# Full-array matrix products written as pairs of 64-column tiles, with the order of steps redrawn, in a two-block audio tower

## The diff under test

A new helper, two_tiles, writes a full-array product as two products: the left half of the weights' columns to partitions 0 to 63 of PSUM, the right half to 64 to 127, both with the whole moving operand. It is used for every full-array product of 128 weight columns and 360 moving columns in the steps mean, var, q, k, s, wo, b2, cb, rk, vw, aw, ab, kk, bon and ro. The transposes of the probabilities (step t) stay full-array products. The list of steps is another one throughout.

```diff
 TABLE = """
-tok.0:01 mean.0:0 tok.0:2 mean.0:1 var.0:0 tok.0:3 mean.0:2 var.0:1 mean.0:3 var.0:2 mean.1:0 var.0:3 mean.1:1 var.1:0
+tok.0:01 mean.0:01 var.0:0 tok.0:23 var.0:1 mean.0:23 mean.1:0 var.0:2 mean.1:1 var.1:0 var.0:3 var.1:1 mean.1:2 q.0:0
...
+            def two_tiles(o, l, r, start=True, stop=True):
+
+                for j in range(2):
+                    last = mm(o[64 * j:64 * j + 64], l[:, 64 * j:64 * j + 64], r, start=start, stop=stop)
+                return last
+
...
-                    mm(bank(c, 0), k("cent"), a(c, src)).then_inc(sem["ln_xc"], 1)
+                    two_tiles(bank(c, 0), k("cent"), a(c, src)).then_inc(sem["ln_xc"], 1)
...
-                    mm(bank(c, 0), k("wq"), a(c, N_))
-                    mm(bank(c, 1), k("wqr"), a(c, N_)).then_inc(sem["q_mm"], 1)
+                    two_tiles(bank(c, 0), k("wq"), a(c, N_))
+                    two_tiles(bank(c, 1), k("wqr"), a(c, N_)).then_inc(sem["q_mm"], 1)
...
-                    mm(bank(c, 0).rearrange("q (h t) -> q h t", t=T), identb,
-                       maskb.unsqueeze(1).broadcast_to([128, NH, T]), stop=False)
-                    mm(bank(c, 0), a(c, QBD_ + 128 * i, 128), a(c, KX_ + i * W), start=False).then_inc(sem["s_mm"], 1)
+                    two_tiles(bank(c, 0).rearrange("q (h t) -> q h t", t=T), identb,
+                              maskb.unsqueeze(1).broadcast_to([128, NH, T]), stop=False)
+                    two_tiles(bank(c, 0), a(c, QBD_ + 128 * i, 128), a(c, KX_ + i * W), start=False).then_inc(sem["s_mm"], 1)
...
-                    mm(bank(c, 1), selb[:, i * 128:i * 128 + 128], part_bf(c, 12)).then_inc(sem["cwb_mm"], 1)
+                    two_tiles(bank(c, 1), selb[:, i * 128:i * 128 + 128], part_bf(c, 12)).then_inc(sem["cwb_mm"], 1)
...
```

More of the change, by code:

```diff
@@ new lines @@
+mean.1:3 q.0:1 k.0:01 v.0:0 var.1:23 s.0:0 e.0:0 q.0:23 k.0:23 v.0:12 t.0:0 s.0:1 e.0:1 s.1:0 v.0:3 e.1:0 pv.0:0 t.0:1
+s.1:1 s.0:2 e.1:1 t.1:0 pv.0:1 s.0:3 s.2:0 e.0:2 t.1:1 t.0:2 e.0:3 e.2:0 pv.1:0 s.2:1 s.1:2 t.0:3 e.2:1 e.1:2 t.2:0
+pv.0:2 s.3:0 e.3:0 s.1:3 t.1:2 pv.1:1 pv.2:0 e.1:3 pv.0:3 s.2:2 t.2:1 t.1:3 s.3:1 e.2:2 pv.1:2 s.2:3 e.3:1 pv.2:1
+t.2:2 t.3:0 s.3:2 s.4:0 e.4:0 e.3:2 pv.3:0 pv.2:2 t.3:1 s.4:1 e.2:3 pv.1:3 t.4:0 s.5:0 t.3:2 t.2:3 e.4:1 pv.3:1 s.3:3
+t.4:1 e.3:3 pv.2:3 s.4:2 e.4:2 pv.3:2 t.3:3 s.5:1 s.4:3 e.4:3 t.4:2 e.5:0 pv.3:3 s.5:2 pv.4:0 e.5:1 pv.4:1 t.4:3 e.5:2
@@ new lines @@
+pv.4:2 t.5:0 s.5:3 e.5:3 s.6:0 pv.4:3 e.6:0 pv.5:0 t.5:12 s.6:12 t.5:3 e.6:1 t.6:0 pv.5:1 e.6:2 pv.5:2 s.7:0 s.6:3
+t.6:12 e.7:0 pv.6:0 e.6:3 s.7:1 e.7:1 pv.5:3 pv.6:1 s.7:2 t.7:0 t.6:3 t.7:1 e.7:2 pv.7:0 s.7:3 pv.6:2 e.7:3 attT.0:0
+pv.6:3 pv.7:1 t.7:23 attT.0:1 pv.7:23 wo.0:0 attT.0:2 wo.0:1 attT.0:3 mean.2:0 wo.0:23 var.2:0 mean.2:123 var.2:123
+gate.0:0123 top2.0:0 hid.0:012 hid.1:0 hid.0:3 hid.1:123 cwT.0:012 cw2.0:0 cwT.0:3 b2.0:0 cw2.0:1 b2.0:1 cb.0:0
+cw2.0:2 b2.0:2 y.0:0 cb.1:0 cw2.0:3 cb.0:1 b2.0:3 cb.0:2 y.0:1 hid.2:0 cb.0:3 cb.1:1 y.0:2 cb.1:2 y.0:3 y.1:0 cb.2:0
@@ new lines @@
+cb.1:3 hid.2:1 hid.3:0 hid.2:2 y.1:1 cb.2:1 y.2:0 cb.3:0 y.1:2 hid.3:1 hid.4:0 hid.2:3 y.2:1 cb.3:1 cb.2:2 y.3:0 y.1:3
+cb.4:0 cb.2:3 hid.3:2 hid.5:0 hid.4:1 hid.3:3 y.4:0 cb.5:0 y.3:1 y.2:2 cb.3:2 cb.4:1 hid.6:0 hid.4:2 hid.5:1 y.5:0
+y.2:3 cb.6:0 y.4:1 cb.3:3 cb.5:1 y.3:2 cb.4:2 hid.7:0 hid.6:1 hid.5:2 hid.4:3 y.6:0 y.5:1 y.4:2 cb.6:1 y.3:3 cb.7:0
+cb.4:3 y.7:0 cb.5:2 hid.7:1 hid.5:3 hid.6:2 y.6:1 cb.7:1 mean.3:0 y.7:1 y.5:2 y.4:3 var.3:0 mean.3:1 cb.6:2 cb.5:3
+var.3:1 hid.7:2 hid.6:3 mixes.0:0 rk.0:0 mixes.0:1 y.6:2 y.5:3 cb.7:2 rk.0:1 vw.0:01 y.7:2 aw.0:01 cb.6:3 ab.0:01
@@ new lines @@
+gh.0:01 gg.0:0 kk.0:0 gg.0:1 bon.0:0 mean.3:2 kb.0:0 var.3:2 hid.7:3 kk.0:1 y.6:3 m.0:0 cb.7:3 y.7:3 bon.0:1 m.1:0
+mixes.0:2 kb.0:1 vt.0:0 mean.3:3 lx.0:0 rk.0:2 lt.0:0 m.0:1 lx.1:0 var.3:3 vw.0:2 mixes.0:3 m.1:1 lt.1:0 aw.0:2 rk.0:3
+vt.0:1 lx.2:0 ab.0:2 vw.0:3 lx.0:1 lt.2:0 gh.0:2 aw.0:3 gg.0:2 kk.0:2 lx.3:0 lt.0:1 ab.0:3 lt.3:0 bon.0:2 lx.1:1 u.0:0
+kb.0:2 gh.0:3 lt.1:1 y2.0:0 gg.0:3 z.0:0 kk.0:3 m.0:2 lx.2:1 bon.0:3 w.0:0 m.1:2 o.0:0 kb.0:3 vt.0:2 lt.2:1 mean.4:0
+lx.0:2 m.0:3 lt.0:2 m.1:3 lx.3:1 lx.1:2 vt.0:3 lt.3:1 lt.1:2 u.0:1 lx.0:3 lx.2:2 var.4:0 y2.0:1 lt.0:3 lt.2:2 lx.1:3
@@ L111 @@
+ro.0:0 z.0:1 lx.3:2 lt.1:3 lt.3:2 mean.5:0 lx.2:3 w.0:1 u.0:2 lt.2:3 var.5:0 y2.0:2 lx.3:3 z.0:2 lt.3:3 o.0:1 u.0:3
+w.0:2 mean.4:1 y2.0:3 o.0:2 var.4:1 z.0:3 mean.4:2 f.0:0 w.0:3 var.4:2 r.0:0 o.0:3 ro.0:1 mean.4:3 ro.0:2 mean.5:1
+var.4:3 mean.5:2 var.5:1 r.1:0 f.0:1 ro.0:3 var.5:2 fo.0:0 mean.5:3 r.0:1 var.5:3 f.0:2 r.1:1 f.0:3 r.0:23 r.1:23
+fo.0:123
 """
@@ L786, in _ @@
                     src = slot(9) if LNS[i] == "gn" else H_
-                    mm(bank(c, 0), k("cent"), a(c, src)).then_inc(sem["ln_xc"], 1)
+                    two_tiles(bank(c, 0), k("cent"), a(c, src)).then_inc(sem["ln_xc"], 1)
                 elif name == "var":
                     pe.wait_ge(sem["ln_sq"], COUNT["mean", i, c])
-                    mm(bank(c, 1), k("mean"), a(c, NORM_SLOTS[LNS[i]][1])).then_inc(sem["ln_var"], 1)
+                    two_tiles(bank(c, 1), k("mean"), a(c, NORM_SLOTS[LNS[i]][1])).then_inc(sem["ln_var"], 1)
                 elif name == "q":
@@ L794, in _ @@
                     pe.wait_ge(sem["ln_out"], COUNT["var", 1, c])
-                    mm(bank(c, 0), k("wq"), a(c, N_))
-                    mm(bank(c, 1), k("wqr"), a(c, N_)).then_inc(sem["q_mm"], 1)
+                    two_tiles(bank(c, 0), k("wq"), a(c, N_))
+                    two_tiles(bank(c, 1), k("wqr"), a(c, N_)).then_inc(sem["q_mm"], 1)
                 elif name == "k":
                     pe.wait_ge(sem["q_mul"], n)
-                    mm(bank(c, 0), k("wk"), a(c, N_))
-                    mm(bank(c, 1), k("wkr"), a(c, N_)).then_inc(sem["k_mm"], 1)
+                    two_tiles(bank(c, 0), k("wk"), a(c, N_))
+                    two_tiles(bank(c, 1), k("wkr"), a(c, N_)).then_inc(sem["k_mm"], 1)
                 elif name == "v":
@@ L842, in _ @@
                     pe.wait_ge(sem["attT"], n)
-                    mm(bank(c, 1), k("wo"), a(c, slot(4))).then_inc(sem["wo_mm"], 1)
+                    two_tiles(bank(c, 1), k("wo"), a(c, slot(4))).then_inc(sem["wo_mm"], 1)
                 elif name == "gate":
@@ L860, in _ @@
                     pe.wait_ge(sem["c_r"], n)
-                    mm(bank(c, 0), k("b2"), a(c, slot(5))).then_inc(sem["b2_mm"], 1)
+                    two_tiles(bank(c, 0), k("b2"), a(c, slot(5))).then_inc(sem["b2_mm"], 1)
                 elif name == "hid":
@@ L892, in _ @@
                     pe.wait_ge(sem["xi"], 4 * n)
-                    mm(bank(c, 0), k("Wr"), a(c, slot(3)))
-                    mm(bank(c, 1), k("Wk"), a(c, slot(5))).then_inc(sem["rk_mm"], 1)
+                    two_tiles(bank(c, 0), k("Wr"), a(c, slot(3)))
+                    two_tiles(bank(c, 1), k("Wk"), a(c, slot(5))).then_inc(sem["rk_mm"], 1)
                 elif name == "vw":
                     pe.wait_ge(sem["rk"], n)
-                    mm(bank(c, 0), k("Wvf"), a(c, slot(6)))
-                    mm(bank(c, 1), k("Aw"), a(c, slot(4))).then_inc(sem["vw_mm"], 1)
+                    two_tiles(bank(c, 0), k("Wvf"), a(c, slot(6)))
+                    two_tiles(bank(c, 1), k("Aw"), a(c, slot(4))).then_inc(sem["vw_mm"], 1)
                 elif name == "aw":
@@ L901, in _ @@
                     pe.wait_ge(sem["vw"], n)
-                    mm(bank(c, 0), k("Aa"), a(c, slot(7)))
-                    mm(bank(c, 1), k("Bw"), a(c, slot(12))).then_inc(sem["aw_mm"], 1)
+                    two_tiles(bank(c, 0), k("Aa"), a(c, slot(7)))
+                    two_tiles(bank(c, 1), k("Bw"), a(c, slot(12))).then_inc(sem["aw_mm"], 1)
                 elif name == "ab":
                     pe.wait_ge(sem["aw_aa"], n)
-                    mm(bank(c, 0), k("Ba"), a(c, slot(13))).then_inc(sem["ab_mm"], 1)
+                    two_tiles(bank(c, 0), k("Ba"), a(c, slot(13))).then_inc(sem["ab_mm"], 1)
                 elif name == "gh":
@@ L919, in _ @@
                     pe.wait_ge(sem["kk_sq"], n)
-                    mm(bank(c, 1), k("mean"), a(c, slot(4))).then_inc(sem["kk_mm"], 1)
+                    two_tiles(bank(c, 1), k("mean"), a(c, slot(4))).then_inc(sem["kk_mm"], 1)
                 elif name == "bon":
@@ L923, in _ @@
                     pe.wait_ge(sem["kk_cl"], n)
-                    mm(bank(c, 1), k("mean"), a(c, slot(8))).then_inc(sem["bon_mm"], 1)
+                    two_tiles(bank(c, 1), k("mean"), a(c, slot(8))).then_inc(sem["bon_mm"], 1)
                 elif name == "m":
@@ L1004, in _ @@
                     pe.wait_ge(sem["gn_g"], n)
-                    mm(bank(c, 0), k("Wo"), a(c, slot(10))).then_inc(sem["ro_mm"], 1)
+                    two_tiles(bank(c, 0), k("Wo"), a(c, slot(10))).then_inc(sem["ro_mm"], 1)
                 elif name == "f":
```

## The program it belongs to

```python
y = _layernorm(einsum('bpi,di->bpd', patches, W) + b)           # tokens
q, k, v = n @ Wq.T, n @ Wk.T, n @ Wv.T                           # rotary on q, k
attn = softmax(q @ k.T / sqrt(HD) + causal);  out = (attn @ v) @ Wo.T
for e in range(8):                                               # two gates of a token are not 0
    acc += cw[:, e] * (gelu(xf @ w1[e] + b1[e]) @ w2[e] + b2[e])
r, k, v = xr @ W_r, xk @ W_k, xv @ W_v
w = DECAY_SCALE * sigmoid(tanh(xw @ A_w) @ B_w + b_w);  a = sigmoid(xa @ A_a @ B_a + b_a)
S = S * exp(w) + (S @ -kk) * (kk * a) + v * k;  o = S @ r        # 45 steps
out = (groupnorm(o) + sum(r * k * r_k) * v) * sigmoid(xg @ A_g) @ B_g @ W_o
h = relu(n @ Wi.T);  2 x  h = relu(h @ (Wr[route] + Ws).T + br + bs);  out = h @ Wo.T
```

## Where the time went without the edit

| what | value |
|---|---|
| time, median of 3 | 340.16 us (339.61 to 340.56) |
| profiled execution, its own time | 339.59 us |
| its span | 337.5 us |
| TensorE matmuls busy | 315.2 us, 93% of the span |
| TensorE weight loads busy | 206.9 us (they overlap the matmuls) |
| VectorE, ScalarE, GpSimd busy | 202.0, 205.5, 141.8 us |
| granted TensorE clock, mean | 0.99 |
| matmul records with full-array 128 x 128 weights and 360 columns, f32 | 224 + 64 |
| the same, bf16 | 32 + 32 |

### One profiled run, no edit

How to read it: one execution, slowest core, us unless ns; L and a number is a source line. 1 busy time by engine, 2 the same in 40 slices (tenths; PEclk the granted TensorE clock), 3 DMA queues, 4 the chain that set the end, 5 groups by cost and what they waited for, 6 DMA issues and landing times.

```text
span 337.5 us, 11772 instructions
## 1 busy us (share of the span) xinstructions
PE 315.2 (93%) x4888; PEld 206.9 (61%) x4888; DVE 202.0 (60%) x414; ACT 205.5 (61%) x386; POOL 141.8 (42%) x142
## 2 busy tenths in 40 slices
PE   3998899999999999999996998898999999999996
PEld 1454667767686653343333444577999878985584
DVE  4368797878833775233349878979785656043202
ACT  1676565554437577776767997986554516756631
POOL 9206899970400005555476322775698000012000
PEclk9999999999999599999999999999999999999999
DMA  7912222222002112121210000000000000000001
GB/s 242 381 57 64 58 60 61 58 64 61 6 6 60 56 56 62 55 64 56 63 33 1 0 0 2 2 2 4 6 5 4 4 5 6 4 2 2 2 26 68
DMA packets 20557, 14.89 MB, mean 44 GB/s; under 512 B 2328, under 2 KB 19352, under 8 KB 20376
## 3 DMA queue, kind: packets, MB, share of 16 engines
q1 hardware_dynamic: 20504, 14.13, 13.3%
HBM read 13.38 MB, written 0.74 MB: 42 GB/s over the span
## 4 chain that ended last, share of the span: by engine, by line
PE 80%; ACT 10%; DVE 7%; POOL 1%; issue 1%; POOLq 0%; DVEq 0%; ACTq 0%
PE PS L762 75%; PE PS L825 5%; ACT L339 2%; ACT arena L357 1%; ACT arena L360 1%; DVE PS L504 1%; ACT arena L402 1%; DVE arena L567 1%; DVE arena L550 1%; POOL arena L310 1%; POOL arena L312 1%; ACT arena L410 1%; ACT arena L414 1%; DVE arena L699 1%; DVE arena L755 1%
## 5 line engine op out<-in xcount | busy, mean ns | idle before, releaser
L762 PE MATMUL PS<-arena,K 128*64 128x360 f32 (+2 forms) x576 | 148.8, 504 | 12.4 <-DVE PS L504 5.3
L762 PE MATMUL PS<-arena 128*45 128x45 f32 (+6 forms) x3392 | 119.0, 219 | 3.5 <-POOL arena L312 1.6
L762 PEld LDWEIGHTS PS<-arena 128*45 128x45 f32 (+4 forms) x3392 | 99.6, 126 | 23.9 <-issue 13.8
L762 PEld LDWEIGHTS PS<-arena,K 128*64 128x64 f32 (+2 forms) x576 | 63.9, 176 | 73.0 <-issue 29.3
L302 POOL TENSOR_TENSOR arena<-arena 128x360 f32<-128x360 f32 x32 | 30.1, 953 | 58.3 <-DVE arena L674 58.2
L674 DVE TENSOR_TENSOR arena<-PS,arena 128x360 f32<-128x360 f32 x32 | 16.9, 531 | 29.8 <-PE PS L762 25.8
L402 ACT ACTIVATE arena<-PS,K 128x720 f32<-128x720 f32 x32 | 26.2, 860 | 8.7 <-PE PS L762 8.4
L550 DVE TENSOR_TENSOR arena<-PS,arena 128x360 f32<-128x360 f32 x24 | 12.7, 531 | 28.9 <-ACT arena L360 28.9
L381 ACT ACTIVATE arena<-arena 128x360 f32<-128x360 f32 x32 | 16.0, 512 | 17.0 <-DVE arena L592 16.9
L291 POOL TENSOR_TENSOR arena<-arena,K 128x360 f32<-128x360 f32 x32 | 24.1, 793 | 0.0
L328 POOL TENSOR_TENSOR arena<-arena 128x360 f32<-128x360 f32 x4 | 3.8, 952 | 44.5 <-DVE arena L558 44.5
(11 more groups left out here) (124 smaller groups left out, 385.5 us busy)
## 6 DMA issues: line engine op xcount, KB each, us to landing
WG<-wr SPq DMA_DIRECT2D x64, 64.0 KB, 1.9
arena<-wr SPq DMA_DIRECT2D x64, 64.0 KB, 1.9
arena<-xT SPq DMA_DIRECT2D x4, 368.0 KB, 5.7
K<-consts SPq DMA_DIRECT2D x1, 1171.0 KB, 10.3
K<-consts SPq DMA_DIRECT2D x1, 852.0 KB, 8.0
out<-arena SPq DMA_DIRECT2D x4, 180.0 KB, 1.9
K<-consts SPq DMA_DIRECT2D x1, 510.0 KB, 6.4
K<-consts SPq DMA_DIRECT2D x1, 352.0 KB, 6.7
```

Of the source, the lines that this page charges most:

```text
L762: return nc.tensor.matmul(o, l, r, start=start, stop=stop)
```

## On the chip

Faster: a run takes 4.2% less time than it did.

The changed kernel takes 325.85 us (324.94 to 326.36, 4 runs) against 339.93 us: a ratio of 0.9581, 95% interval 0.9552 to 0.9609. It is 14.1 us faster, where 8 us slower had been forecast, and lies outside the range.

The account below looks back on a forecast made before the run. The prediction took TensorE to bound the kernel: scores +5, other f32 products +7, masks +1 and gate spreads -3 us gave +10 us, 80% of it on the chain +8, so 348 us, with a range of 335 to 357.

Parts of the forecast that it names:

- TensorE bounds the kernel, so a product's cost goes into the end almost in full: Whole kernel: TensorE matmuls hold 80% of the chain that ended last, nearly everywhere without gaps between steps.
- A pair of 64-column tiles takes 0.77 us, 0.12 to 0.16 more than a full product: Rewritten f32 products: 32 score products at +0.16 add 5 us; 112 others at +0.12, half counted, add 7 us.
- The 0.12 us at the low end: Expert stage pair at 0.77 us against attention projections at 0.645 us each; applied to the other 112 f32 products.
- the mask's +1: Attention stage: mask products, written in two tiles, may add 0.04 us each, +1 us in all.
- the sum: All terms on TensorE together: +10 us, of which 80% on the chain gives +8 us.
- The 0.10 us that a gate spread: Expert stage: spreads take 0.26 us against the mask's 0.16; if that is switching, 32 x 0.10 returns 3 us.
- The new list saves little, since few waits are left: Order of steps throughout: the new order was expected to save little, with few waits left to fill.
- The way to the other side, about 335 us: Everywhere on TensorE: some 200 switches removed at 0.10 us return 20 us, plus filled waits; faster overall had chance 0.27.
- the 18 us set against them: TensorE time the two-tile products were taken to add, set against the 20 us returned by removed switches.

## Looking back

### Why the prediction was wrong

The main cause of the gain is that the array's tile shape changes half as often. TensorE's program uses full-array products and tiles of 64 columns, 64 rows, 64 x 64 and 32 columns in turn, and a change of shape between neighbours cost 0.15 us on average (32.2 us for 215 changes in the trace of the kernel before). The rewritten products and the new list cut the changes to 106, and their cost to 15.7 us; the span of the profiled execution fell by 14.7 us. The delay is 0.096 us on the last matmul record ahead of a change and up to 0.10 us on the first behind it. The Trainium skill, TensorEngine Tiling (Array Packing), Key Properties, says that changing the tiling mode drains TensorE; the delay ahead of a change in this case's traces agrees with it, and its 0.096 us are measured here.

Point by point:

- **TensorE bounds the kernel, so a product's cost goes into the end almost in full: right in the main.** TensorE was busy for 93% of the span before and after, and with the whole change 16.5 us less for changes of shape gave 14.7 us. It is not exact: with the two-tile products alone, under the old list, the changes cost 11.3 us less in the trace and the kernel took 8.4 us less, because TensorE then waited longer for other engines.
- **A pair of 64-column tiles takes 0.77 us, 0.12 to 0.16 more than a full product: wrong, and the step that turned the sign.** It was read from one row of the expert stage, 12 records in 2.32 us, as three pairs of one product. But the timeline merges neighbours of the same line and tiles under the first one's shape. The weight loads of the same stretch of the kernel before (start us, us, engine line op) show what the row held:

```profile
152.33 0.10 PEld L762 LDWEIGHTS PS<-arena,KB 128*128 128x128 bf16 x1 [0.56 <-issue]
152.59 0.20 PEld L762 LDWEIGHTS PS<-arena,K 128*64 128x64 f32 x4 [0.16 <-ACT arena L402]
153.35 0.30 PEld L762 LDWEIGHTS PS<-arena,K 64*128 64x128 f32 x4 [0.56 <-DVE arena L674]
154.15 0.20 PEld L762 LDWEIGHTS PS<-arena,K 128*64 128x64 f32 x4 [0.50 <-issue]
154.91 0.10 PEld L762 LDWEIGHTS PS<-arena,KB 128*128 128x128 bf16 x1 [0.56 <-issue]
```

  A 64-column pair, a 64-row pair and a 64-column pair follow each other between two full-array products: every pair stood between two changes of shape. The 0.77 us are 0.605 for a pair and, for a change, 0.15 (64 columns) or 0.20 (64 rows). Among its like, a pair takes 0.605 us, within 1 ns as long as the full-array product. The two added weight loads and starts, which I made responsible, add nothing to the time from start to start. The 0.12 us at the low end came from a second slip: 0.645 us for a projection is a quarter of a busy time of 2.58 us, which runs on past the next start; the next step started 2.52 us after the first projection, at 28.11, and 0.096 of that stand ahead of a change, so a projection too took 0.605. Without this term and the mask's +1 the sum holds no loss (-3 us instead of +10).
- **The 0.10 us that a gate spread (the bf16 product that spreads an expert's gate over the partitions) takes beyond a mask product is a change of shape that the rewriting returns: right, but counted at 32 places.** The spread's median went from 0.246 to 0.153 us. A price of 0.10 to 0.20 us stood at all 215 changes, also where small tiles meet the transposes. Counting neighbours of different shape in the list of steps would have given 215 and 106.
- **The new list saves little, since few waits are left: wrong.** With the new list and the old full-array products the kernel took 333.7 and 335.0 us in two measurements, 5 to 7 us less than before. 2.7 us of that are 18 fewer changes of shape, since the list puts like shapes beside each other; the rest is probably waits, though the traces show only about 1 us of them and the size stays open. The two-tile products alone, with the old list, took 331.9 us (8.4 less); both together are 14.1 less. The times thus add up to within 1 us, while the changes do not: 76 and 18 go with either part alone, 109 with both.
- **The way to the other side, about 335 us, had the true mechanism**: that switches between full array and tiles cost 0.10 us everywhere, with some 200 removed. About half as many were removed, at 0.15 us each, which is nearly the same sum; the 18 us set against them did not exist, so the time was 325.85 us and not 335.

That a product in two tiles is cheaper by itself is ruled out: with the mask and score products of all 32 score steps put back to the full array, the number of changes is 110 and the kernel took 324.8 us, no slower. With the masks alone put back, a change stands inside each score step, 152 in all, and it took 328.4 us.

### What to carry to other kernels

Where TensorE is the bound and its program mixes tile shapes, count the changes of shape between neighbours, at some 0.15 us each here, and remove them, by writing full-array products in the tile shape of their neighbours (a product of 360 columns took no longer so, here) or by placing like shapes together. Then redraw the order of steps for the new lengths: under the old order, part of what the changes gave went into longer waits here. Before a merged timeline row is divided by its count, check in the weight loads that all its records have the one shape.

### What the runs showed of the hardware

- A product of 360 f32 columns takes 0.605 us from start to start, whether as one full-array product, as two concurrent 64-column tiles with the same moving operand, or as two 64-row tiles; the records of two tiles that run side by side mostly start 6 to 7 ns apart.
- The cost of a change of shape has two parts: 0.096 us on the last pass (matmul record) ahead of it, and a part on the first pass behind it that depends on the product: for f32 products of 360 columns 0.10 us with weights of 128 columns and 0.05 with 64, for a bf16 product with full-array weights 0.01 us.
- The stretches at half clock differ from one execution of a kernel to another: none and 6.8 us in two traces of the same program, the kernel before with the new list. They cost 2 to 5 us (estimates) where 3.4 to 10.2 us ran at half clock, as much as some of the effects looked for here.
